# Attention and mixture-of-experts kernel: value products spread over the heads, front part rearranged, transposes of the probabilities last in each step

## The diff under test

Front part: weights of q, k and v are loaded in whole rows, and ScalarE and VectorE put them into the order of the heads while splitting them (`pieces`); images, positions and embedded rows are moved in one transfer per row of patches instead of one per sequence; small constants are loaded earlier. The clearing of the expert slots and of the extra output rows moves from GpSimd's queue, ahead of the loop, to ScalarE's queue inside the first turn. Loop: one value chunk of the next sequence is done in each of the steps 4 to 10 and the last one behind the keys, the transposes of the probabilities come at the end of a step, the projection of the first half of the tokens moves into step 9 and that of the second half to the end of the turn, around the first scores of the next sequence. The layer norm and the routing of a sequence run in the next turn, between the heads; SyncE's, GpSimd's, ScalarE's and VectorE's programs are reordered to fit.

```diff
-COUNT_STEP = 8
-XT_STEP = 8
-V_CHUNKS = ((0,), (1,), (2, 3))
+STEPS = range(2, 11)
...
-        pv = [("pv", g) for g in range(HEADS)]
         q = [("q", n) for n in range(4)]
         k = [("k", n) for n in range(4)]
...
-        turn = xt + [pv[5], v[0], pv[6], v[1], pv[7]] + v[2:4] + y + q + k + [("zt", 0), v[4], v[5], ("log", 0)] + v[6:]
+        xt, y, routing = [("xt", 0)], [("y", 0), ("y", 1)], [("zt", 0), ("log", 0), ("cnt", 0)]
+
+        def turn(follows, leads):
+            uses = []
+            for s in STEPS:
+                uses += xt if s == 2 and leads else []
+                uses += [("pv", s - 3)] if s >= 3 else []
+                uses += routing[0:1] if s == 5 and follows else []
+                uses += routing[1:2] if s == 6 and follows else []
+                uses += y[0:1] if s == 9 else []
+                uses += [v[s - 4]] if s >= 4 and leads else []
+            uses += q[0:1] if leads else []
+            uses += routing[2:] if follows else []
+            uses += q[1:] + k + v[7:] if leads else []
...
-            "after": [("cnt", 0)],
+            "before": xt + v[:4] + q + k + v[4:],
+            "first": turn(False, True),
+            "mid": turn(True, True),
+            "last": turn(True, False),
...
+        def pieces(dst, src, third):
+
+
+
+            dst = dst[:, third * W:(third + 1) * W]
+            if third == 2:
+                return [(dst, src)]
+            dst = dst.rearrange("p (n c) -> p n c", c=2 * D)
+            src = src.rearrange("p (n k d) -> p n k d", k=2, d=D)
+            both = lambda t: t.rearrange("p n (k d) -> p n k d", k=2)
+            return [(both(dst[:, :, 0:256]), src[:, :, :, 0:128]), (both(dst[:, :, 256:]), src[:, :, :, 128:D])]
...
             def load_images(r):
                 src = x[r * SEQS:(r + 1) * SEQS].rearrange("b c (g y) w -> b g c (y w)", y=PATCH)
-                for s in range(SEQS):
-                    sp.dma_start(img[s * GRID:(s + 1) * GRID, :, :], src[s]).then_inc(images_loaded, 16)
+                for g in range(GRID):
+                    sp.dma_start(img[g * SEQS:(g + 1) * SEQS, :, :], src[:, g]).then_inc(images_loaded, 16)
 
             def load_third(n):
                 raw = w_raw[n % 2]
                 cols = slice(n * W, (n + 1) * W)
-                load_w(raw[:, 0, :], w_qkv[0:128, cols], n, w_loaded[n])
+                sp.dma_start(raw[:, 0, :], w_qkv[0:128, cols]).then_inc(w_loaded[n], 16)
                 for half in range(2):
-                    load_w(raw[half * D1:(half + 1) * D1, 1, :], w_qkv[128:D, cols], n, w_loaded[n])
+                    sp.dma_start(raw[half * D1:(half + 1) * D1, 1, :], w_qkv[128:D, cols]).then_inc(w_loaded[n], 16)
...
             def store_images(r):
                 sp.wait_ge(emb_ready, GRID * (r + 1))
-                for s in range(SEQS):
-                    first = (r * SEQS + s) * S + 1
-                    dst = h_rows[first:first + IMG_T - 1, :].rearrange("(h w) d -> h w d", w=GRID)
-                    sp.dma_start(dst, emb[s * GRID:(s + 1) * GRID, :, :]).then_inc(emb_stored, 16)
+                for g in range(GRID):
+                    dst = sequences[r * SEQS:(r + 1) * SEQS, 1 + g * GRID:1 + (g + 1) * GRID, :]
+                    sp.dma_start(dst, emb[g * SEQS:(g + 1) * SEQS, :, :]).then_inc(emb_stored, 16)
+
+            sequences = h_rows[0:N, :].rearrange("(b s) d -> b s d", s=S)
...
             sp.wait_ge(w_low, 1)
             load_third(2)
+            sp.dma_start(proj_bias[:], b_proj.rearrange("(a d) -> a d", a=1).to_broadcast([T0, D])).then_inc(const_loaded, 16)
+            with nc.allow_non_contiguous_dma(reason="few small columns"):
+                gate_cols = gate_w.rearrange("e d -> d e")
...
+            def store_tokens(b):
+                sp.wait_ge(h_mid_ready, b + 1)
+                for t in range(2):
+                    for first, m in ((0, 80), (80, (T1 if t else T0) - 80)):
+                        sp.dma_start(out[bass.ds(b * S + (T0 * t + first), m), :],
+                                     h_mid[first:first + m, t, :]).then_inc(h_mid_stored, 16)
+
             def turn(i, part, two_follow=True):
+                load_v(i, 1)
+                if two_follow:
+                    next_h(i + 2)
                 if part != "first":
-                    sp.wait_ge(h_mid_ready, i)
-                load_v(i, 1)
+                    store_tokens(i - 1)
+                load_tokens(sp, h_res, i, res_loaded)
                 if part == "last":
 
                     sp.wait_ge(ring_full, position("mid", LAST - 1, ("v", 7)))
                     load_expert(0)
-                load_tokens(sp, h_res, i, res_loaded)
+                    double_o(i, part, 0)
+                    double_o(i, part, 1)
+                    return
+                for loaded in v_loaded:
+                    sp.wait_ge(loaded, i * 64 + 64)
+                store_v(part, i, 0, 1, 2, 3)
                 double_o(i, part, 0)
-                if part == "last":
...
+                store_v(part, i, 4)
+                sp.wait_ge(ring_full, position(part, i, ("pv", HALF - 1)))
+                load_v(i + 1, 0)
+                store_v(part, i, 5, 6)
+                double_o(i, part, 1)
+                double_q(i, part)
+                store_v(part, i, 7)
 
             sp.wait_ge(stage1_done, 4)
-            sp.wait_ge(pads_ready, 2)
...
-            for e in range(E):
-                dst = slot_rows[e * SLOTS:(e + 1) * SLOTS, :].rearrange("(t p) d -> p t d", p=TM)
-                pool.dma_start(dst, empty_row[:].unsqueeze(1).to_broadcast([TM, CHUNKS * TILES, ROW])).then_inc(slots_cleared, 16)
-            pool.dma_start(out[N:N + SLOTS, :].rearrange("(t p) d -> p t d", p=TM),
-                           empty_row[:, 0:D].unsqueeze(1).to_broadcast([TM, CHUNKS * TILES, D])).then_inc(slots_cleared, 16)
...
@@ -767,26 +792,33 @@
 
             def turn(i, part, start, two_follow=True):
                 step.turn(start)
-                for g in range(HEADS):
...
+                follows = part != "first"
+                normed(0, i)
+                if follows:
+                    ln2_scale(i - 1)
+                normed(1, i)
                 residual(i)
-                if part != "first":
...
+                normed(2, i)
+                if follows:
+                    rms_scale(i - 1)
+                normed(3, i)
+                normed(4, i)
                 if two_follow:
                     ln1_start(i + 2)
                     step(rs_polish(0))
+                normed(5, i)
+                if two_follow:
+                    for t in range(2):
+                        ln1_apply(t)
+                normed(6, i)
+                normed(7, i)
+                if follows:
+                    rank(i - 1)
+                    scatter(i - 1)
                 return step.n
 
...
             pads = [q_h[:, :, ROWS:], q_l[:, ROWS:], q_l1[:], o_l1[:], k_h[:, ROWS:], k_l[:, ROWS:], k_hl[:, ROWS:],
-                    xt_h[:], xt_l[:], xt_l1[0:64, :], h_in[:], h_res[:], base[:], z_row[:], pt2_h[:, :, :, SP:], pt2_l[:, :, :, SP:]]
...
             def third_high(n):
-                a.wait_ge(w_loaded[n], 16 * (12, 12, 3)[n])
-                cols = slice(n * W, (n + 1) * W)
-                nc.scalar.copy(wq_h[:, cols], w_raw[n % 2][:, 0, :])
-                nc.scalar.copy(wq_hb[0:D1, cols], w_raw[n % 2][0:D1, 1, :])
-                nc.scalar.copy(wq_hl[:, cols], w_raw[n % 2][:, 1, :]).then_inc(w_high, 1)
+                a.wait_ge(w_loaded[n], 16 * 3)
+                raw = w_raw[n % 2]
+                for dst, src in pieces(wq_h[:], raw[:, 0, :], n) + pieces(wq_hb[0:D1], raw[0:D1, 1, :], n) + pieces(wq_hl[:], raw[:, 1, :], n):
+                    last = nc.scalar.copy(dst, src)
+                last.then_inc(w_high, 1)
 
...
+            def clear_slots(e):
+                dst = slot_rows[e * SLOTS:(e + 1) * SLOTS, :].rearrange("(t p) d -> p t d", p=TM)
+                a.dma_start(dst, empty_row[:].unsqueeze(1).to_broadcast([TM, CHUNKS * TILES, ROW])).then_inc(slots_cleared, 16)
+
+            def clear_out():
+                a.dma_start(out[N:N + SLOTS, :].rearrange("(t p) d -> p t d", p=TM),
+                            empty_row[:, 0:D].unsqueeze(1).to_broadcast([TM, CHUNKS * TILES, D])).then_inc(slots_cleared, 16)
+
             def turn(i, part):
-                nxt = part != "last"
-                for s in range(2, HEADS + 3):
-                    if 4 <= s <= HEADS:
-                        o_high(i, part, s - 4)
+                follows, leads = part != "first", part != "last"
+                exps(i, 0)
+                exps(i, 1)
+                for s in STEPS:
...
+                    if part == "first" and s - 2 < E:
+                        clear_slots(s - 2)
+                    if part == "first" and s == HEADS + 2:
+                        clear_out()
+                    if s == 2 and leads:
```

(232 more changed lines are left out.)

219 lines of the change are left out of this document (45 added, 174 removed).

## What the kernel has to compute

```python
h = tok(x)                                   # patches @ W.T + b, class token, positions
h = concatenate([h, txt], axis=1)            # 32 x 165 x 192
def attn(x):                                 # x is layernorm(h)
    q, k, v = split(x @ W_qkv + b_qkv, 3)    # each reshaped to b, HEADS, n, 192
    energy = einsum("bhqd,bhkd->bhqk", q, k)
    a = softmax(energy) / sqrt(192)
    out = einsum("bhal,bhlv->bhav", a, v)
    return out.reshape(b, n, HEADS * 192) @ W_proj + b_proj
h = h + attn(layernorm(h))
h = h + ffn(layernorm(h))                    # gate, top 2 of 8 experts, capacity, silu(g) * u, w2
```

## Baseline

| | before |
|---|---|
| median of 3 runs | 2623.43 us (2617.48 to 2642.18) |
| profiled execution: its time | 2595.98 us |
| profiled execution: span | 2594.2 us |
| TensorE matmuls busy | 2194.5 us (85%) |
| VectorE busy | 1560.5 us (60%) |
| ScalarE busy | 1212.8 us (47%) |
| GpSimd busy | 1161.3 us (45%) |
| mean granted TensorE clock | 0.901 |

### Its profile

How to read it: one execution, slowest core, us unless ns; L and a number is a source line. 1 busy time by engine, 2 the same in 40 slices (tenths; PEclk the granted TensorE clock), 3 DMA queues, 4 the chain that set the end, 5 groups by cost and what they waited for, 6 DMA issues and landing times.

```text
span 2594.2 us, 58933 instructions
## 1 busy us (share of the span) xinstructions
PE 2194.5 (85%) x18574; PEld 2085.1 (80%) x18574; DVE 1560.5 (60%) x5133; ACT 1212.8 (47%) x3988; POOL 1161.3 (45%) x2170
## 2 busy tenths in 40 slices
PE   3208999898999998999999899999999688999997
PEld 2208988888888888888888888888888578888887
DVE  2404656666666666666666666666666466666664
ACT  2204445545554554455545545545455244444443
POOL 0111344434444444344444434444443446767677
PEclk9656989989999999899999989889998789999999
DMA  6553444444434434344444434434443333333332
GB/s 161 129 138 80 108 108 101 96 99 100 111 98 108 116 94 101 95 110 97 109 116 97 102 97 110 95 91 103 118 102 94 75 64 64 66 66 64 64 67 28
DMA packets 302984, 249.28 MB, mean 96 GB/s; under 512 B 91391, under 2 KB 293715, under 8 KB 302876
## 3 DMA queue, kind: packets, MB, share of 16 engines
q1 hardware_dynamic: 257644, 217.42, 33.9%
q0 software_dynamic: 45296, 31.31, 7.4%
HBM read 121.53 MB, written 108.18 MB: 89 GB/s over the span
## 4 chain that ended last, share of the span: by engine, by line
PE 33%; issue 32%; POOL 21%; DVE 6%; DMA 3%; SPq 2%; POOLq 1%; ACT 1%; DVEq 0%; ACTq 0%
PE bank L1525 29%; POOL slot_rows L753 7%; POOL probs L766 2%; PE bank L1690 2%; POOL tick L649 2%; POOL rs L697 2%; DVE zs L1447 1%; PE bank L1808 1%; DMA slot_rows<-z_row,slot_i 1%; SPq L453 1%; DMA bias_raw<-in_L_attn_b_qkv 1%; POOL h_res L759 1%; POOL rms L723 1%; POOLq L437 1%; DVE zs L1446 1%
## 5 line engine op out<-in xcount | busy, mean ns | idle before, releaser
L766 POOL TENSOR_TENSOR probs<-probs,row_inv 83x330 f32<-83x330 f32 x256 | 187.7, 733 | 574.2 <-DVE row_inv L1275 574.2
L1525 PE MATMUL bank<-pt_h,v_h 83*128 83x168 f32 (+1 forms) x1024 | 285.5, 281 | 0.4 <-issue 0.4
L1525 PE MATMUL bank<-pt_l,v_h 83*128 83x168 f32 (+1 forms) x1024 | 273.7, 269 | 0.0
L1525 PE MATMUL bank<-pt_h,v_l 83*128 83x168 f32 (+1 forms) x1024 | 271.8, 269 | 0.0
L943 ACT ACTIVATE probs<-bank,neg_max 83x165 f32<-83x165 f32 x512 | 197.6, 391 | 134.3 <-DVE neg_max L1271 134.3
L753 POOL DMA_INDIRECT slot_rows<-z_row,slot_i x128 | 219.8, 1717 | 46.3 <-issue 37.5
L649 POOL TENSOR_TENSOR tick<-tick 1x1 f32<-1x1 f32 x331 | 69.9, 218 | 355.6 <-DVE slot_i L1266 129.5
L836 POOL DMA_INDIRECT out_rows<-y_out,token_i x128 | 205.9, 1609 | 47.8 <-issue 38.7
L1525 PE MATMUL bank<-k_h,q_h 128*83 128x166 f32 x512 | 139.4, 272 | 101.1 <-DVE k_hl L1177 57.6
L928 ACT ACTIVATE v_out<-bank 96x384 fp32r<-96x384 f32 (+1 forms) x256 | 124.5, 487 | 213.4 <-PE bank L1525 203.4
L1185 DVE SCALAR_TENSOR_TENSOR v_out<-bank,v_out 96x384 fp32r<-96x384 f32 (+1 forms) x256 | 139.0, 552 | 129.9 <-ACT v_out L928 128.1
(11 more groups left out here) (253 smaller groups left out, 8452.9 us busy)
## 6 DMA issues: line engine op xcount, KB each, us to landing
v_rows<-v_out SPq DMA_DIRECT2D x128, 288.0 KB, 2.7
v_h<-v_rows SPq DMA_DIRECT2D x128, 288.0 KB, 4.1
v_l<-v_rows SPq DMA_DIRECT2D x128, 288.0 KB, 5.8
v_rows<-v_out SPq DMA_DIRECT2D x128, 240.0 KB, 2.4
q_h<-q_h SPq DMA_DIRECT2D x32, 330.0 KB, 3.3
slot_rows<-empty_row POOLq DMA_DIRECT2D x8, 1313.0 KB, 24.4
zs_in<-slot_rows SPq DMA_DIRECT2D x32, 328.2 KB
up_raw<-in_L_ffn_w SPq DMA_DIRECT2D x8, 768.0 KB, 6.4
```

The source lines that it names most:

```text
L766: nc.gpsimd.tensor_tensor(p, p, row_inv[:, g, :].unsqueeze(2).to_broadcast([T0, 2, S]), ALU.mult).then_inc(probs_ready, 1)
L1525: last = nc.tensor.matmul(dst, lhs, rhs, start=start and n == 0, stop=stop and n == len(pairs) - 1)
```

## Measured

Change in run time: +8.9%.

The changed kernel is slower: a median of 2866.19 us (2845.20 to 2898.71) against 2622.77 us, a ratio of 1.0892 (95% interval 1.0782 to 1.1001).

What follows compares the result with a forecast made beforehand. The prediction took a serial front and a TensorE-held loop as bounds: 2623 - 55 (front) - 100 (loop), experts untouched, gives 2468 us, range 2385 to 2555; faster 0.89, within 1% 0.06, slower 0.05.

Steps and rivals of the forecast that it cites:

- the boundary between turns: Loop, last key chunk and first exponential before the next scores: 42 of 46 idle us, 4.6 us per turn, mostly to go.
- new waits of 4 to 5 us: Loop, per turn: VectorE's added work inside the steps and GpSimd's residual add ahead of the third head's scaling.
- 3.2 us per turn: Loop: gain left from up to 8 us per turn after the new waits, in 31 turns about -100 us.
- Its turn of 55 us: Loop before the change: nine turns take about 500 us, 55 us each, with TensorE busy 454 of the 500.
- half speed at the boundary: Loop: clock falls to 0.50 there, some 10 us run at half speed, about 4 us more per turn, mostly to go.
- The prediction's way to the slower side: Early in every turn, residual load and layer norm chain stop TensorE 10 us, clock stays low: 2635 us; slower 0.05.
- 65 us won: Front: some 55 us from clearing and pads off the token load's path, perhaps 10 from fewer, larger transfers and fewer collisions.
- 10 us given back in the first turn: First turn: the moved clearing shares the DMA engines with stores and loads of values, costing 10 us.

## Afterwards

### Why the prediction was wrong

**The main cause of the slowdown is the place of the transposes of the probabilities.** Put last in a step, they are followed at once by the value product that needs them, with the copy on ScalarE and the subtraction on VectorE still to come, each behind a value chunk's. TensorE then stands 1.1 to 1.4 us ahead of each of the last three value products, 4.0 us per turn, and its clock falls behind these waits. With the transposes alone put back to the front of the step the kernel took 2601.93 us instead of 2866.19 us, 264 us less; the whole loss was 243 us. No other part of the change was taken back with the transposes, so this shows their place to be the cause. Set against the old loop with the same new front (2553.48 us), the new loop loses 313 us; the place of the transposes is 264 of them.

**The prediction took the loop's bound for the boundary between turns and saw the new waits elsewhere.** It said that TensorE waits 4.6 us per turn for the last key chunk and the first exponential, that the new order covers this, and that new waits of 4 to 5 us come from VectorE's fuller steps and from the residual add ahead of the third head's scaling; 3.2 us per turn were to be left as gain. The first half held: the wait for the key chunk fell from 29.8 to 3.7 us in 500 us of the loop. The step that failed is the place and the price of the new waits. They measured about 8 us per turn (8.5 us idle, of which 0.5 us is left of the boundary), 6.6 us of it ahead of value products and most of that in steps 8 to 10, where no scores stand between transposes and product. The diff showed this order, and the trace of the kernel before had the pieces: a copy of 0.4 us, a subtraction of 0.5 us, and ahead of each the work on a value chunk, 0.5 us on either engine. The prediction did not walk that chain. (Its turn of 55 us was in truth one of 57.4 us; that slip is too small to matter.)

**The clock was counted as a gain of the cure, and not as a price of new waits.** The prediction said that half speed at the boundary costs about 4 us per turn, and that most would come back. The cost was read rightly (8.4 us per turn at 0.50, so 4.2 us lost), but it did not come back: the changed kernel spent 21.5 us per turn at 0.50, and the mean clock over 29 turns fell from 0.93 to 0.84. Of the ten us that a turn grew (57.4 to 67.4 us), 3.4 us are idle time and about 6.5 us are half speed. That the waits in the late steps bring it about is shown in two ways. Of the 51 falls of the clock in 29 turns, 42 came within 3 us of the end of a wait ahead of a value product; 29 of them, with 406 of the 624 us at 0.50, came behind the waits of steps 8 to 10. And with 36 useless matmuls per turn put into the waiting places of steps 8 to 10, no fall stood behind those any more, the clock rose to 0.91 to 0.94, and the kernel took 2710.10 us, 156 us less than without them. The page "TensorE: Matmul & The Clock Gate" of the Trainium skill, section "A second HAM failure mode: psum-queue depth-cycling", says of another kernel that frequent short idles between groups of matmuls make the clock swing between its two levels. The traces agree: after the change the clock went between 1.00 and 0.50 in every turn, the falls standing behind waits of 0.7 to 3.5 us.

**The prediction's way to the slower side named a real wait, but not the one that decided.** It said that the residual load and the layer norm chain might stop TensorE for 10 us early in every turn, for 2635 us (its own terms, 2623 - 55 + 31 x 2, give 2630). In the changed kernel TensorE lost 10.1 us in 500 us there, 1.4 us per turn. Once the transposes were first, this wait came out: 54.6 us in 500 us, 6 us per turn, and the turn stayed at 58.9 us. Moving the residual add from ahead of the third head's scaling to behind the seventh's gave 116 us more, to 2486.33 us.

**The front was right in its sum, in part by luck.** Forecast were 65 us won and 10 us given back in the first turn, 55 us net. The front alone, with the old loop, took 2553.48 us, 64 us less than before. The first transposes of tokens came 85.6 us earlier (101.9 instead of 187.5 us), and the first turn of the changed kernel was about 25 us longer than its others, while ScalarE's program stood 32 us issuing the clearing. So both terms were too small, and the errors cancel. That the issuing is what the first turn loses is read from the timeline; no run puts the clearing elsewhere.

**The spreading of the value chunks was right as an idea.** With the transposes last, grouping the chunks again made the kernel 107 us slower (2973.17 us); with the transposes first, 183 us slower (2784.53 against 2601.93 us). In the second pair TensorE's idle time per turn is the same (7.0 and 6.8 us) and the clock is not (0.80 and 0.90): grouped, a wait of up to 4.3 us for the first exponential comes back at the boundary between turns, and most of the time at half speed begins there. The prediction's idea that chunks cover this boundary holds.

**The other moves in the loop are not cleared.** With the transposes first and the chunks grouped, which is near the old order of both, the kernel took 2784.53 us; the old loop with the same new front took 2553.48 us. These 231 us lie in the rest of the rearrangement: the residual add's place, the projection in halves, and the layer norm and routing moved to the next turn. Of these only the residual add was moved back, worth 116 us with the chunks spread. With the chunks spread, the transposes first and the residual add later, the new loop wins: 2486.33 us. The parts do not add up independently: each changes what the others have to cover.

What stays open: why a turn at nearly the same idle time sometimes takes 60 and sometimes 79 us. The rows show where the clock falls, but behind the same wait of 1.3 us it stayed at 0.50 for 3.4 us in one turn and for 30.7 us in another, and neither the rows nor these runs say why. Open too is what the projection in halves and the later layer norm and routing cost by themselves.

### What to carry to other kernels

When the order inside a step changes, walk the chain from each producer through the other engines' queues to its consumer, and count what stands between the two on the bound engine; work that is "last in the step" has nothing behind it when the next step starts with its consumer. Price a wait on TensorE at more than its length, since the clock after it goes too: here the clock's part was the larger one, 6.5 of ten us per turn. Total idle time does not give that price: two orders with 7 us idle per turn ran at mean clocks of 0.80 and 0.90. A cured wait may only uncover the next, so look at the same wait table after each cure before a part is judged.

### What the runs showed of the hardware that was not expected

Useless matmuls made a kernel faster: 1152 more of them in all, in places where TensorE waited, took 156 us off 2866.19 us, as the granted clock of the loop rose from 0.84 to 0.925.

Waits of about a microsecond were followed by long stretches at half speed: behind waits of 1.3 us the clock stood at 0.50 for 30.7 us in ten of 29 turns, while TensorE worked.

Issuing a large transfer can hold the issuing engine as long as a whole step: single clearings of 1313 KB on ScalarE's queue held its program for 10.16 and 6.46 us, while others of the same size took 0.32 us to issue. What makes the difference no run tests. The page "DMA: Bandwidth & Descriptors" of the Trainium skill, section "Issuing engines are not separate DMA queues", calls the time on the sequencer to start a transfer usually small beside the transfer itself. The rows here differ for these transfers, and they decide for this kernel: the same clearing took a median of 24.4 us from issue to landing before the change, so that 10.16 us is not small beside it.
